# Shared expert by plain fp32 products, beside scatters written out batch by batch

## The chip, the cores and the metric

The kernel runs on one core of one Trainium2 chip. The metric is the device time of one execution in microseconds. TensorE multiplies matrices (PE in the profile, PEld its weight loads), VectorE (DVE), ScalarE (ACT) and GpSimd (POOL) work element by element, and SyncE (SP) issues most of the transfers. GpSimd also issues the indirect ones, which write or read rows at places that a list of indices names. The engines run side by side and wait for each other by semaphores.

## The reference

Two layers of gated cross attention and feed-forward over `x`, 32 batches of 256 rows of 256 features, all in fp32. The part that the change touches is the feed-forward of the first layer, a mixture of 16 experts with a shared expert beside it:

```python
x = x + tanh(g_ffn[0]) * L0_ffn(layernorm(x))
# L0_ffn, with x the normalised rows:
scores = sigmoid(x @ gate_weight.T);  topk_w, topk_idx = top_k(scores, 2)
y      = sum over the two experts e of  w_e * ((silu(x @ We_gate[e]) * (x @ We_up[e])) @ We_down[e])
shared = (silu(x @ Ws_gate) * (x @ Ws_up)) @ Ws_down          # 256 -> 256 (twice) -> 256
return y + shared
```

Every row goes through the shared expert, and through two of the sixteen.

## The kernel before

The kernel is written engine by engine: each stage has one program per engine, the programs of all stages stand one behind the other on that engine, and the order on every engine is written out by hand. The stages are: first attention with the router's statistics (0 to about 440), routing (to 541), shared expert and scatters (541 to 714), the expert tiles (716 to 960), second attention, and the second feed-forward.

In the shared stage the unit is a batch (256 rows, two tiles of 128), 32 of them. `slots` unrolls the first and last turns and puts the rest into a hardware loop. GpSimd's program alone is a plain Python loop over the 32 batches, in both kernels. For batch i:

- VectorE's `norm` normalises the batch's rows into the row buffer `xb[i % 4]` (L1250). It waits until the scatters that last read this buffer have landed (`sent`).
- GpSimd sends each of the two row tiles to its two expert slots in DRAM, four indirect transfers (L1202).
- TensorE's `turn` transposes the rows (L1356, four transpositions). ScalarE copies the result with rounding to fp32r (`xsTh`, L1317), VectorE subtracts it from the exact one (`xsTl`, L1256).
- TensorE's `gate_up` multiplies (L1369): two projections, two halves of 128 columns, two halves of the contraction, and three products for each: high by high, low by high, high by low. An fp32 product is thus put together from three in the faster format fp32r; that is 24 products.
- ScalarE applies silu (`sg`, L1323), VectorE multiplies by the up projection (`hs`, L1264), ScalarE rounds (`hsh`, L1329), VectorE takes the low part (`hsl`, L1268).
- TensorE's `down` multiplies again, 12 products (L1380), and VectorE adds the result to `x` (`residual`, L1274).

TensorE's order in a turn is `turn(i + 2)`, `gate_up(i + 1)`, `down(i)`. VectorE's is `low_x(i + 2)`, `gated(i + 1)`, `residual(i)`, `low_h(i + 1)`, `norm(i + 4)`. The weights' high and low parts are made in the first attention: ScalarE's two casts (L775, L776) and GpSimd's two subtractions (L1047, L1048).

SyncE loads the expert weights in this stage, each load released by a count of `xb`. The first expert tile's load (L1429) waits for all scatters' landing and for the last residual. The expert stage (`turn`, `gate_up`, `turn_h`, `down` at L1446, L1465, L1474, L1480) has plain fp32 products of the same column count; there are 144 tiles. GpSimd makes the ternary weights of the last feed-forward (L1217 to L1219) behind its last scatter.

The second attention begins with ScalarE's two casts `wh` (L744), VectorE takes the low parts `wl` from them (L908), and TensorE needs both in its projections.

Of the kernel before, what the change touches and what calls it, by code (L numbers as in the profile page):

```python
# [18 lines left out]
F32 = mybir.dt.float32  # L19
# [70 lines left out]
def build(nc, a, out):  # L90

    ctx = ExitStack()
    with ctx:
# [59 lines left out]

        w_sgu = w1r[:, 0, :].rearrange("p (k u n) -> p k u n", k=2, u=2)
        w_sdn = w1r[:, 1, 0:2 * D].rearrange("p (k n) -> p k n", k=2)
        w_sguh, w_sgul = (mb(n, [P, 2, 2, INTER_S], F32R) for n in ("w_sguh", "w_sgul"))
        w_sdnh, w_sdnl = (mb(n, [P, 2, D], F32R) for n in ("w_sdnh", "w_sdnl"))
        hot = mb("hot", [P, TOPK, TILES, E])
        zeros = mb("zeros", [P, MT_TILES * D // BATCH // 8])

# [133 lines left out]
        def attention(L):  # L294
# [75 lines left out]
            def _(sp):  # L370
# [14 lines left out]
                def load(i, r):  # L385
                    par = r % 2
                    if par == 0:
                        if not early(i, 4):
                            wait(sp, q("v_mm"), i - 2)
                        sp.dma_start(ctx2[r // 2][:],  # L390
                                     a["ctxT"].rearrange("(k p) n -> p k n", p=P)[:, :, bass.ds(i * CTX, 2 * CTX)]
                                     ).then_inc(S(q(f"ctx_in{r // 2}")), 16)
                    if L == 0 and there(i + 2):
                        wait(sp, q("bn"), 2 * (i + 1))
                        load_x(i + 2, par)
                    if L == 0:
                        if early(i, 1):
                            sp.wait_ge(S("zeros"), 1)
                            for u, n in enumerate(("Ws_gate", "Ws_up")):
                                sp.dma_start(w_sgu[:, :, u], a[n].rearrange("(k p) n -> p k n", p=P)  # L400
                                             ).then_inc(S("moe_in"), 16)
                            sp.dma_start(w_sdn, a["Ws_down"].rearrange("(k p) n -> p k n", p=P)
                                         ).then_inc(S("moe_in"), 16)
                            sp.dma_start(w2r[:], a["w2T"].rearrange("(c p) n -> p c n", p=P)).then_inc(S("ffn_in"), 16)
                            sp.dma_start(cw[:], a["conv_w"]).then_inc(S("ffn_in"), 16)
                            sp.dma_start(cb[:], a["conv_b"]).then_inc(S("ffn_in"), 16)
                        elif last(i, BATCH - 1):
                            sp.wait_ge(S("ws_low"), 1)
                            sp.dma_start(w1r[:], a["w1T"].rearrange("(k p) n -> p k n", p=P)).then_inc(S("ffn_in"), 16)
                        rows = MT_TILES * D // BATCH  # L410
                        sp.dma_start(slot_x.rearrange("(p t) d -> p (t d)", p=P)[:, bass.ds(rows * i, rows)],
                                     repeat(zeros[:], [[0, 8], [1, rows // 8]])).then_inc(S("zero_out"), 16)
# [255 lines left out]
            def _(act):  # L668
# [68 lines left out]
                def router_keep(i):  # L737
                    wait(act, "logit_mm", i + 1)
                    act.activation(logits[:, bass.ds(TPB * i, TPB), :].rearrange("p a b -> p (a b)"), banks[3][:, 0:TPB * E],
                                   ACT.Copy).then_inc(S("logits"), 1)  # L740

                wait(act, q("w_in"), 64)
                for n, w in enumerate((0, 3)):
                    act.activation(wh[:, n], w_att[:, w], ACT.Copy).then_inc(S(q("wh")), 1)  # L744
# [2 lines left out]
                def body(i, r):  # L747
# [24 lines left out]
                        router_keep(i - 2)  # L772
                    if router and early(i, 1) and i == 0:
                        act.wait_ge(S("moe_in"), 16 * 3)
                        act.activation(w_sguh[:], w_sgu, ACT.Copy).then_inc(S("ws_high"), 1)  # L775
                        act.activation(w_sdnh[:], w_sdn, ACT.Copy).then_inc(S("ws_high"), 1)  # L776
                turns(act, body)


# [193 lines left out]
            def _(pool):  # L973
# [58 lines left out]
                def body(i, r):  # L1032
                    par = r % 2
                    if combine and there(i + 4):
                        gather(i + 4, par)
                    if there(i + 3):
                        rsqrt(i + 3)
                    if there(i + 2):
                        spread(i + 2, par)
                    if router and there(i - 2):  # L1040
                        keep(i - 2, par)
                        router_rsqrt(i - 2)
                    if router and there(i + 2):
                        add_bias(i + 2)
                    if router and early(i, 1) and i == 0:
                        pool.wait_ge(S("ws_high"), 2)
                        pool.tensor_tensor(w_sgul[:], w_sgu, w_sguh[:].bitcast(F32), ALU.subtract)  # L1047
                        pool.tensor_tensor(w_sdnl[:], w_sdn, w_sdnh[:].bitcast(F32), ALU.subtract).then_inc(S("ws_low"), 1)  # L1048
                turns(pool, body)


# [126 lines left out]

        SENDS = 4
        xb = [bb(f"xb{i}", [P, TPB, D]) for i in range(SENDS)]  # L1180
        xsTh, xsTl = ([bb(f"{n}{i}", [P, 2, SEQ], F32R) for i in (0, 1)] for n in ("xsTh", "xsTl"))
        sg = bb("sg", [P, 2, SEQ])
        hs = bb("hs", [P, 2, SEQ])
        hsh, hsl = bb("hsh", [P, 2, SEQ], F32R), bb("hsl", [P, 2, SEQ], F32R)

        def flat(t):
            return t[:].rearrange("p k n -> p (k n)")
# [35 lines left out]
        def _(dve):  # L1223
# [27 lines left out]
                                            stat_r[:, bass.ds(TPB * i + t, 1)], ALU.subtract, ALU.mult)  # L1251
                ins.then_inc(S("xb"), 1)

            def low_x(i, par):
                wait(dve, "xsT", i + 1)
                dve.tensor_tensor(flat(xsTl[par]), bk(par, 0)[:], flat(xsTh[par]).bitcast(F32),  # L1256
                                  ALU.subtract).then_inc(S("xsTl"), 1)

            def gated(i, par):
                wait(dve, "sg", i + 1)  # L1260
                wait(dve, "su_mm", i + 1)
                if not early(i, 1):
                    wait(dve, "hsl", i)
                dve.tensor_tensor(flat(hs), flat(sg), bk(par, 2)[:], ALU.mult).then_inc(S("hs"), 1)  # L1264

            def low_h(i, par):
                wait(dve, "hsh", i + 1)
                dve.tensor_tensor(flat(hsl), flat(hs), flat(hsh).bitcast(F32), ALU.subtract).then_inc(S("hsl"), 1)  # L1268

            def residual(i, par):  # L1270
                wait(dve, "sd_mm", i + 1)
# [7 lines left out]
            for r in range(SENDS):  # L1279
                norm(r, r)  # L1280
            weight_means()
            low_x(0, 0)
            low_x(1, 1)
            tiles_experts()
            gated(0, 0)
            low_h(0, 0)

            def body(i, r):

                par = r % 2  # L1290
                left = BATCH - i if isinstance(i, int) else BATCH
                if left > 2:
                    low_x(i + 2, par)
                if left > 1:
                    gated(i + 1, 1 - par)
                residual(i, par)
                if left > 1:
                    low_h(i + 1, 1 - par)
                if left > SENDS:
                    norm(i + SENDS, r)  # L1300
            slots(dve, BATCH, body, unroll=SENDS)
# [2 lines left out]
        def _(act):  # L1304
# [8 lines left out]
            def high_x(i, par):  # L1313
                wait(act, "xsT_mm", i + 1)
                if not early(i, 2):
                    wait(act, "su_mm", i - 1)
                act.activation(flat(xsTh[par]), bk(par, 0)[:], ACT.Copy).then_inc(S("xsT"), 1)  # L1317

            def silu(i, par):
                wait(act, "sgt_mm", i + 1)  # L1320
# [1 line left out]
                    wait(act, "hs", i)  # L1322
                act.activation(flat(sg), bk(par, 1)[:], ACT.Silu).then_inc(S("sg"), 1)  # L1323

            def high_h(i, par):
                wait(act, "hs", i + 1)
                if not early(i, 1):
                    wait(act, "sd_mm", i)
                act.activation(flat(hsh), flat(hs), ACT.Copy).then_inc(S("hsh"), 1)  # L1329

            high_x(0, 0)
            high_x(1, 1)
            silu(0, 0)
            high_h(0, 0)

            def body(i, par):
                left = BATCH - i if isinstance(i, int) else BATCH
# [1 line left out]
                    high_x(i + 2, par)  # L1339
                if left > 1:  # L1340
                    silu(i + 1, 1 - par)
                    high_h(i + 1, 1 - par)
            slots(act, BATCH, body)

        @part("tensor")
        def _(pe):
            pe.wait_ge(S("slotted"), 1)
            pe.wait_ge(S("ws_low"), 1)

            def turn(i, r):  # L1350
                wait(pe, "xb", i + 1)
                if not early(i, 2):
                    wait(pe, "xsTl", i - 1)
                for t in range(TPB):
                    for k in range(2):
                        mm = pe.transpose(bk(r % 2, 0)[:, k * SEQ + t * P:k * SEQ + (t + 1) * P],  # L1356
# [1 line left out]
                mm.then_inc(S("xsT_mm"), 1)  # L1358

            def gate_up(i, par):  # L1360
                wait(pe, "xsTl", i + 1)
                passes = [(w_sguh, xsTh[par]), (w_sguh, xsTl[par]), (w_sgul, xsTh[par])]
                for u in range(2):
                    if not early(i, 2):
                        wait(pe, ("sg", "hs")[u], i - 1)
                    for h in range(2):
                        for n, (w_, x_) in enumerate(passes):
                            for k in range(2):
                                mm = pe.matmul(bk(par, 1 + u)[:, h * SEQ:(h + 1) * SEQ], w_[:, k, u, h * P:(h + 1) * P],  # L1369
                                               x_[:, k, :], start=n == 0 and k == 0, stop=n == 2 and k == 1)  # L1370
                    mm.then_inc(S(("sgt_mm", "su_mm")[u]), 1)

            def down(i, par):
                wait(pe, "hsl", i + 1)
                if not early(i, 2):
                    wait(pe, "xs_out", i - 1)
                for t in range(TPB):
                    for n, (h_, w_) in enumerate([(hsh, w_sdnh), (hsl, w_sdnh), (hsh, w_sdnl)]):
                        for k in range(2):
                            mm = pe.matmul(bk(par, 3)[:, t * D:(t + 1) * D], h_[:, k, t * P:(t + 1) * P],  # L1380
                                           w_[:, k, :], start=n == 0 and k == 0, stop=n == 2 and k == 1)
                mm.then_inc(S("sd_mm"), 1)

            turn(0, 0)
# [647 lines left out]
```

## Time and profile before

| | |
|---|---|
| median of 3 runs | 1853.4 us (1849.9 to 1858.35) |
| profiled execution | 1859.39 us |
| its span on the core | 1857.6 us |
| mean granted TensorE clock | 0.943 of full speed |
| TensorE busy over the span | 1602.5 us (86%) |
| VectorE | 1325.1 us (71%) |
| ScalarE | 1014.4 us (55%) |
| GpSimd | 849.0 us (46%) |

The busy shares are means over stages with different limits. Durations of matmuls overlap, since they are pipelined: what a matmul takes from TensorE is read from the start of one record to the start of the next, not from its own duration. An fp32 product stands as two records, an fp32r product as one.

### The profile page before, as it was taken

To read this page: it belongs to the slowest core of one execution; us is meant where nothing else is said; L and a number is where in the kernel's file an instruction comes from. 1 tells how busy PE (TensorE), PEld (TensorE's weight loads), DVE (VectorE), ACT (ScalarE), POOL (GpSimd) and SP (SyncE) were. 2 spreads that over 40 slices of the span, in tenths; PEclk is the share of its full clock that TensorE was granted. 3 is DMA by queue.
4 is the path that set the end of the run, shared out by engine and by line. 5 is a ranking of instruction groups with operands and counts; after the bars stand their busy time and mean duration, and the time that the engine had idled before them with its cause. 6 is when DMAs were issued, how large, how long until landed. Compare 5 with 4: busy or idle time off the path is not lost.

```text
span 1857.6 us, 45080 instructions
## 1 busy us (share of the span) xinstructions
PE 1602.5 (86%) x15095; PEld 1283.9 (69%) x15096; DVE 1325.1 (71%) x3243; ACT 1014.4 (55%) x1632; POOL 849.0 (46%) x1024
## 2 busy tenths in 40 slices
PE   5999999999749998999967999999994677787787
PEld 4677777777539897888855777777773466666665
DVE  3677777776497664555546787878774699999986
ACT  2565665665413332333323555555553688888895
POOL 2434334334127778000025556555631676766762
PEclk7999999999759999999986999999998699999998
DMA  5222222231004444555541111111100000000001
GB/s 172 59 64 59 69 73 58 62 86 43 1 24 151 162 146 126 157 157 158 158 126 49 43 53 49 40 44 49 52 12 1 0 18 24 23 17 22 23 24 35
DMA packets 123149, 125.02 MB, mean 67 GB/s; under 512 B 12096, under 2 KB 112448, under 8 KB 123072
## 3 DMA queue, kind: packets, MB, share of 16 engines
q1 hardware_dynamic: 110784, 90.42, 16.5%
q0 software_dynamic: 12288, 33.57, 5.6%
q8 instruction: 48, 0.79, 0.2%
q14 instruction: 29, 0.24, 0.0%
HBM read 61.03 MB, written 62.91 MB: 67 GB/s over the span
## 4 chain that ended last, share of the span: by engine, by line
PE 60%; ACT 13%; DVE 12%; POOL 8%; issue 6%; DMA 1%; SPq 0%; ACTq 0%; DVEq 0%; POOLq 0%
PE psum L515 7%; PE psum L1465 7%; PE psum L524 7%; POOL slot_x L1202 7%; PE psum L560 6%; ACT prob L715 5%; PE psum L464 5%; PE psum L537 3%; PE psum L451 3%; PE psum L1480 3%; PE psum L1912 3%; PE psum L482 3%; ACT q L1760 2%; PE psum L1446 2%; DVE cv L1665 2%
## 5 line engine op out<-in xcount | busy, mean ns | idle before, releaser
L715 ACT ACTIVATE prob<-psum 77x2048 f32<-77x2048 f32 x128 | 239.9, 1874 | 129.1 <-PE psum L515 129.1
L864 DVE TENSOR_REDUCE mx<-psum 128x8 f32<-128x616 f32 x256 | 204.4, 798 | 103.8 <-PE psum L482 100.8
L1859 POOL TENSOR_TENSOR cv<-cv,left 128x512 f32<-128x512 f32 x128 | 162.7, 1286 | 87.9 <-DVE cv L1665 87.9
L1202 POOL DMA_INDIRECT slot_x<-xb,slot x128 | 131.5, 1027 | 79.4 <-DVE xb L1250 41.0
L981 POOL TENSOR_TENSOR rstd<-var,half_neg 128x2 f32<-128x2 f32 x64 | 45.8, 715 | 266.3 <-DVE var L810 266.3
L998 POOL TENSOR_TENSOR kBh<-kTh,cst 128x308 fp32r<-128x308 f32 x128 | 87.0, 699 | 145.2 <-ACT kTh L682 64.4
L1465 PE MATMUL psum<-w_gu,xeT 128*128 x576 | 152.4, 387 | 0.0
L1912 PE MATMUL psum<-xqh,w1q 128*128 128x512 f32 x256 | 94.5, 452 | 56.0 <-DVE cv L1665 49.4
L1028 POOL DMA_INDIRECT yg<-slot_y,idx x128 | 126.7, 990 | 34.3 <-issue 34.2
L524 PE MATMUL psum<-prob,vt 77*32 77x256 f32 x2048 | 127.2, 390 | 5.5 <-ACT prob L715 4.1
L1540 DVE TENSOR_TENSOR he<-ge,psum 128x128 f32<-128x128 f32 x144 | 41.5, 288 | 122.4 <-ACT ge L1531 122.4
L1465 PEld LDWEIGHTS psum<-w_gu,xeT 128*128 128x128 f32 x576 | 107.3, 191 | 23.5 <-issue 10.3
L482 PE MATMUL psum<-kBh,qh 64*128 64x308 f32 x512 | 107.6, 417 | 16.2 <-DVE mx L864 10.9
L1531 ACT ACTIVATE ge<-psum 128x128 f32<-128x128 f32 x144 | 39.9, 277 | 142.7 <-PE psum L1465 142.7
L1770 ACT ACTIVATE left<-psum,cw 128x510 f32<-128x510 f32 x128 | 89.2, 697 | 49.4 <-PE psum L1912 44.0
L722 ACT ACTIVATE oR<-psum 128x512 f32<-128x512 f32 x128 | 76.4, 597 | 67.7 <-PE psum L524 67.7
L482 PEld LDWEIGHTS psum<-kBh,qh 64*128 64x128 f32 x512 | 49.2, 189 | 83.6 <-issue 58.1
L1665 DVE SCALAR_TENSOR_TENSOR cv<-psum,cw,cv 128x510 f32<-128x510 f32 x128 | 93.9, 742 | 15.8 <-ACT cv L1771 14.6
L1771 ACT ACTIVATE cv<-psum,cb,cw 128x512 f32<-128x512 f32 x128 | 101.0, 789 | 0.0
L977 POOL MEMSET mx<- 128x256 f32 x2 | 0.6, 313 | 219.1 <-DMA slot_y<-ye 219.1
L524 PEld LDWEIGHTS psum<-prob,vt 77*32 77x32 f32 x2048 | 60.9, 111 | 53.0 <-ACT prob L715 15.7
L1912 PEld LDWEIGHTS psum<-xqh,w1q 128*128 128x128 f32 x256 | 43.2, 200 | 76.3 <-DVE cv L1665 62.8
(236 smaller groups left out, 4813.7 us busy)
## 6 DMA issues: line engine op xcount, KB each, us to landing
slot_x<-zeros SPq DMA_DIRECT2D x32, 576.0 KB, 4.5
xe<-slot_x SPq DMA_DIRECT2D x144, 128.0 KB, 2.0
slot_y<-ye SPq DMA_DIRECT2D x144, 128.0 KB, 1.7
x<-in_x SPq DMA_DIRECT2D x32, 256.0 KB, 3.0
out<-x SPq DMA_DIRECT2D x32, 256.0 KB, 2.1
ctx<-in_ctxT SPq DMA_DIRECT2D x32, 154.0 KB
slot_x<-xb,slot POOLq DMA_INDIRECT x128, 2.4
w_dn<-in_We_down SPq DMA_DIRECT2D x2, 1024.0 KB, 6.0
```

The source lines that it names most:

```text
L482: mm = pe.matmul(pair[:, 512 * g:512 * g + 4 * CTX], qh[par][rows, hf, t * P:(t + 1) * P], kBh[par][rows, hf].rearrange("p s k -> p (s k)" ...
L515: mm = pe.matmul(banks[j][0:CTX, r * SEQ:(r + 1) * SEQ], w_, m_, start=n == 0, stop=n == 3)
L524: mm = pe.matmul(banks[r // 2][32 * c:32 * (c + 1), r % 2 * SEQ:(r % 2 + 1) * SEQ], vt[0:CTX, par, 4 * r + c, :], prob[0:CTX, 4 * r + c, : ...
L560: mm = pe.matmul(pj[:, t * D:(t + 1) * D], o_[:, k, t * P:(t + 1) * P], w_[:, 1, k, :], start=n == 0 and k == 0, stop=n == 2 and k == 1)
L715: act.activation(prob[0:CTX, HH * hf:HH * (hf + 1), :].rearrange("p h n -> p (h n)"), row_banks[0:CTX, :], ACT.Exp, scale=DK ** -0.5).then ...
L864: dve.tensor_reduce(mx[:, t, :].rearrange("p (g s r) -> p g s r", g=2, s=2)[:, :, :, 2 * hf:2 * hf + 2], pair.rearrange("p (g c) -> p g c" ...
L1028: pool.indirect_dma_start(yg[par][:, n, :], None, slot_y[:], bass.IndirectOffsetOnAxis(ap=idx[par][:, n:n + 1], axis=0)).then_inc(S(f"yg{p ...
L1202: pool.indirect_dma_start(slot_x[:], bass.IndirectOffsetOnAxis(ap=slot[:, k, TPB * i + t:TPB * i + t + 1], axis=0), xb[r][:, t, :], None). ...
L1465: mm = pe.matmul(bk(r % 2, 1)[:, 0:2 * INTER], xeT[r % 2][:, k, :], weights_of(w_gu[:, k], register), start=k == 0, stop=k == 1)
L1665: dve.scalar_tensor_tensor(cv[par][:, c, :, 0:SEQ - 1], h_bank(c)[:, :, 1:SEQ], cw[:, c, 2:3], cv[par][:, c, :, 0:SEQ - 1], ALU.mult, ALU. ...
L1859: pool.tensor_tensor(o, o, left[:, c, :, :].rearrange("p b n -> p (b n)"), ALU.add).then_inc(S("conv"), 1)
L1912: mm = pe.matmul(banks[1 + c % 2][:], w1q[:, k, c * P:(c + 1) * P], part_[:, k, :, :].rearrange("p b n -> p (b n)"), start=n == 0 and k == ...
```

## The change

The shared expert is computed by plain fp32 products.

- The weights are no longer split: one fp32 copy of each (`w_sguk`, `w_sdnk`), by ScalarE. GpSimd's two subtractions go. SyncE's load of `w1T` and TensorE's start of the stage wait for ScalarE's casts.
- ScalarE's copy of the transposed rows stays, in fp32 (`xsT`), and `low_x`, `high_h` and `low_h` go. `hs` gets two buffers, and `gated` waits for the down products of two batches earlier.
- `gate_up` has 8 fp32 products instead of 24 in fp32r, `down` 4 instead of 12.
- In the second attention, ScalarE waits for all 144 expert outputs before its two casts. The smaller weight tiles move the buffers that are laid out behind them.

The diff, cut to its core:

```diff
-        w_sguh, w_sgul = (mb(n, [P, 2, 2, INTER_S], F32R) for n in ("w_sguh", "w_sgul"))
-        w_sdnh, w_sdnl = (mb(n, [P, 2, D], F32R) for n in ("w_sdnh", "w_sdnl"))
+        w_sguk = mb("w_sguk", [P, 2, 2, INTER_S])
+        w_sdnk = mb("w_sdnk", [P, 2, D])
...
-                            sp.wait_ge(S("ws_low"), 1)
+                            sp.wait_ge(S("ws_high"), 2)
...
+                if L == 1:
+                    act.wait_ge(S("ye"), MT_TILES)
                 wait(act, q("w_in"), 64)
...
-                        act.activation(w_sguh[:], w_sgu, ACT.Copy).then_inc(S("ws_high"), 1)
-                        act.activation(w_sdnh[:], w_sdn, ACT.Copy).then_inc(S("ws_high"), 1)
+                        act.activation(w_sguk[:], w_sgu, ACT.Copy).then_inc(S("ws_high"), 1)
+                        act.activation(w_sdnk[:], w_sdn, ACT.Copy).then_inc(S("ws_high"), 1)
...
-                    if router and early(i, 1) and i == 0:
-                        pool.wait_ge(S("ws_high"), 2)
-                        pool.tensor_tensor(w_sgul[:], w_sgu, w_sguh[:].bitcast(F32), ALU.subtract)
-                        pool.tensor_tensor(w_sdnl[:], w_sdn, w_sdnh[:].bitcast(F32), ALU.subtract).then_inc(S("ws_low"), 1)
...
-        xsTh, xsTl = ([bb(f"{n}{i}", [P, 2, SEQ], F32R) for i in (0, 1)] for n in ("xsTh", "xsTl"))
+        xsT = [bb(f"xsT{i}", [P, 2, SEQ]) for i in (0, 1)]
         sg = bb("sg", [P, 2, SEQ])
-        hs = bb("hs", [P, 2, SEQ])
-        hsh, hsl = bb("hsh", [P, 2, SEQ], F32R), bb("hsl", [P, 2, SEQ], F32R)
+        hs = [bb(f"hs{i}", [P, 2, SEQ]) for i in (0, 1)]
...
-                if not early(i, 1):
-                    wait(dve, "hsl", i)
-                dve.tensor_tensor(flat(hs), flat(sg), bk(par, 2)[:], ALU.mult).then_inc(S("hs"), 1)
+                if not early(i, 2):
+                    wait(dve, "sd_mm", i - 1)
+                dve.tensor_tensor(flat(hs[par]), flat(sg), bk(par, 2)[:], ALU.mult).then_inc(S("hs"), 1)
...
-            low_x(0, 0)
-            low_x(1, 1)
             tiles_experts()
             gated(0, 0)
-            low_h(0, 0)
...
-                passes = [(w_sguh, xsTh[par]), (w_sguh, xsTl[par]), (w_sgul, xsTh[par])]
...
-                        for n, (w_, x_) in enumerate(passes):
-                            for k in range(2):
-                                mm = pe.matmul(bk(par, 1 + u)[:, h * SEQ:(h + 1) * SEQ], w_[:, k, u, h * P:(h + 1) * P],
-                                               x_[:, k, :], start=n == 0 and k == 0, stop=n == 2 and k == 1)
+                        for k in range(2):
+                            mm = pe.matmul(bk(par, 1 + u)[:, h * SEQ:(h + 1) * SEQ], w_sguk[:, k, u, h * P:(h + 1) * P],
+                                           xsT[par][:, k, :], start=k == 0, stop=k == 1)
...
-                    for n, (h_, w_) in enumerate([(hsh, w_sdnh), (hsl, w_sdnh), (hsh, w_sdnl)]):
-                        for k in range(2):
-                            mm = pe.matmul(bk(par, 3)[:, t * D:(t + 1) * D], h_[:, k, t * P:(t + 1) * P],
-                                           w_[:, k, :], start=n == 0 and k == 0, stop=n == 2 and k == 1)
+                    for k in range(2):
+                        mm = pe.matmul(bk(par, 3)[:, t * D:(t + 1) * D], hs[par][:, k, t * P:(t + 1) * P],
+                                       w_sdnk[:, k, :], start=k == 0, stop=k == 1)
```

## Rows read from the trace of the kernel before

**Rows 1.** The chain of waits, 520 to 760: start, duration, what.
```profile
542.80 1.41 POOL slot_x L1202
...
712.03 2.40 DMA slot_x<-xb,slot
714.58 2.01 DMA xe<-slot_x
```

**Rows 2.** The page's groups: busy and mean ns of one, idle before, releaser.
```profile
L1202 POOL DMA_INDIRECT slot_x<-xb,slot x128 | 131.5, 1027 | 79.4 <-DVE xb L1250 41.0
```

**Rows 3.** Waits, 540 to 740: total, times, longest.
```profile
POOL slot_x L1202 <- issue: 38.4, 126, 0.3
...
DVE xb L1250 <- DMA slot_x<-xb,slot: 20.0, 8, 5.8
...
PE psum L1356 <- DVE xb L1250: 16.1, 5, 7.6
```

**Rows 4.** Timeline of TensorE's products, late: start, duration, engine, line, count, idle before.
```profile
693.52 0.48 PE L1369 MATMUL psum<-xsTh,w_sguh 128*128 128x256 f32 x2
...
698.17 0.48 PE L1369 MATMUL psum<-xsTh,w_sguh 128*128 128x256 f32 x2
...
702.49 0.40 PE L1369 MATMUL psum<-xsTh,w_sguh 128*128 128x256 f32 x2
...
706.46 0.39 PE L1380 MATMUL psum<-w_sdnl,hsh 128*128 128x256 f32 x2
```

**Rows 5.** Timeline, the shared stage's last products and residual.
```profile
709.68 0.39 PE L1380 MATMUL psum<-w_sdnl,hsh 128*128 128x256 f32 x2
...
710.11 0.88 DVE L1274 SCALAR_TENSOR_TENSOR x<-psum,tg,x 128x256 f32<-128x256 f32 x2 [1.75 <-PE psum L1380]
```

**Rows 6.** Timeline of TensorE in the expert stage.
```profile
803.22 1.03 PE L1465 MATMUL psum<-w_gu,xeT 128*128 x4
804.09 0.27 PE L1474 MATMUL psum<-cst,he 128*128 128x128 f32 x1
...
804.41 0.60 PE L1480 MATMUL psum<-w_dn,heT 128*128 x2
804.85 1.03 PE L1465 MATMUL psum<-w_gu,xeT 128*128 x4
```

**Rows 7.** Timeline, the shared stage's first copy and first products.
```profile
543.16 0.60 ACT L1317 ACTIVATE xsTh<-psum 128x512 fp32r<-128x512 f32 x1 [32.74 <-PE psum L1356]
...
545.08 0.79 PE L1369 MATMUL psum<-xsTh,w_sguh 128*128 128x256 f32 x2 [1.16 <-DVE xsTl L1256]
```

**Rows 8.** Windows: busy (count) of PE, PEld, DVE, ACT, POOL; PEclk, DMA share, GB/s.
```profile
545.00:549.90 4.90, 4.83 (x22) 4.83 (x23) 4.87 (x4) 1.44 (x2) 4.29 (x3) 0.50 0.19 64
760.00:860.00 100.00, 100.00 (x541) 84.00 (x540) 52.28 (x181) 38.77 (x120) 0.00 (x0) 1.00 0.52 157
```

**Rows 9.** Timeline, TensorE's next transpositions after a late landing.
```profile
608.13 1.08 PE L1356 MATMUL psum<-cst,xb 128*128 128x128 f32 x4 [1.90 <-DVE xb L1250]
```

**Rows 10.** Timeline, from the last experts into the second attention.
```profile
957.30 1.14 ACT L744 ACTIVATE wh<-w_att 128x512 fp32r<-128x512 f32 x2
...
958.76 0.95 DVE L1553 COPY ye<-psum 128x256 f32<-128x256 f32 x2 [0.31 <-PE psum L1480]
...
974.38 1.30 DVE L908 TENSOR_TENSOR wl<-w_att,wh 128x512 fp32r<-128x512 f32 x2
```

**Rows 11.** Timeline of GpSimd in the first attention.
```profile
58.87 2.38 POOL L1047 TENSOR_TENSOR w_sgul<-w1r,w_sguh 128x1024 fp32r<-128x1024 f32 x1 [3.72 <-ACT w_sdnh L776]
...
63.44 1.36 POOL L998 TENSOR_TENSOR kBh<-kTh,cst 128x308 fp32r<-128x308 f32 x2 [0.28 <-PE psum L515]
```

**Rows 12.** Timeline, three scatter-stage rows of GpSimd and VectorE.
```profile
702.44 0.96 POOL L1202 DMA_INDIRECT slot_x<-xb,slot  x1 [0.30 <-issue]
...
703.48 0.68 DVE L1268 TENSOR_TENSOR hsl<-hs,hsh 128x512 fp32r<-128x512 f32 x1
...
703.70 1.29 POOL L1202 DMA_INDIRECT slot_x<-xb,slot  x1 [0.30 <-issue]
```

More of the change, by code:

```diff
@@ L1252, in norm @@
                 ins.then_inc(S("xb"), 1)
[L1254 to L1257, printed above, removed]
             def gated(i, par):
@@ L1261, in gated @@
                 wait(dve, "su_mm", i + 1)
-                if not early(i, 1):
-                    wait(dve, "hsl", i)
-                dve.tensor_tensor(flat(hs), flat(sg), bk(par, 2)[:], ALU.mult).then_inc(S("hs"), 1)
-            def low_h(i, par):
-                wait(dve, "hsh", i + 1)
-                dve.tensor_tensor(flat(hsl), flat(hs), flat(hsh).bitcast(F32), ALU.subtract).then_inc(S("hsl"), 1)
+                if not early(i, 2):
+                    wait(dve, "sd_mm", i - 1)
+                dve.tensor_tensor(flat(hs[par]), flat(sg), bk(par, 2)[:], ALU.mult).then_inc(S("hs"), 1)
             def residual(i, par):
@@ L1291, in body @@
                 left = BATCH - i if isinstance(i, int) else BATCH
-                if left > 2:
-                    low_x(i + 2, par)
                 if left > 1:
@@ L1296, in body @@
                 residual(i, par)
-                if left > 1:
-                    low_h(i + 1, 1 - par)
                 if left > SENDS:
@@ L1316, in high_x @@
                     wait(act, "su_mm", i - 1)
-                act.activation(flat(xsTh[par]), bk(par, 0)[:], ACT.Copy).then_inc(S("xsT"), 1)
+                act.activation(flat(xsT[par]), bk(par, 0)[:], ACT.Copy).then_inc(S("xsT"), 1)
             def silu(i, par):
@@ L1323, in silu @@
                 act.activation(flat(sg), bk(par, 1)[:], ACT.Silu).then_inc(S("sg"), 1)
[L1325 to L1329, printed above, removed]
             high_x(0, 0)
@@ L1333, in _ @@
             silu(0, 0)
-            high_h(0, 0)
             def body(i, par):
@@ L1341, in body @@
                     silu(i + 1, 1 - par)
-                    high_h(i + 1, 1 - par)
             slots(act, BATCH, body)
@@ L1347, in _ @@
             pe.wait_ge(S("slotted"), 1)
-            pe.wait_ge(S("ws_low"), 1)
+            pe.wait_ge(S("ws_high"), 2)
             def turn(i, r):
@@ L1352, in turn @@
                 if not early(i, 2):
-                    wait(pe, "xsTl", i - 1)
+                    wait(pe, "xsT", i - 1)
                 for t in range(TPB):
@@ L1360, in gate_up @@
             def gate_up(i, par):
-                wait(pe, "xsTl", i + 1)
-                passes = [(w_sguh, xsTh[par]), (w_sguh, xsTl[par]), (w_sgul, xsTh[par])]
+                wait(pe, "xsT", i + 1)
                 for u in range(2):
@@ L1366, in gate_up @@
                     for h in range(2):
-                        for n, (w_, x_) in enumerate(passes):
-                            for k in range(2):
-                                mm = pe.matmul(bk(par, 1 + u)[:, h * SEQ:(h + 1) * SEQ], w_[:, k, u, h * P:(h + 1) * P],
-                                               x_[:, k, :], start=n == 0 and k == 0, stop=n == 2 and k == 1)
+                        for k in range(2):
+                            mm = pe.matmul(bk(par, 1 + u)[:, h * SEQ:(h + 1) * SEQ], w_sguk[:, k, u, h * P:(h + 1) * P],
+                                           xsT[par][:, k, :], start=k == 0, stop=k == 1)
                     mm.then_inc(S(("sgt_mm", "su_mm")[u]), 1)
             def down(i, par):
-                wait(pe, "hsl", i + 1)
+                wait(pe, "hs", i + 1)
                 if not early(i, 2):
```

## The prediction

> **What bounds the kernel now.** All numbers are microseconds of the profiled execution unless marked otherwise. The chain of waits, cut to the stretch in which the shared expert is computed while GpSimd writes the token rows to their expert slots, says what ends it: scatter after scatter on GpSimd from 542.80, the last at 712.03 with 2.40 to its landing, then the load of the first expert tile at 714.58 [rows 1]. The page has 128 scatters with a mean of 1.027 [rows 2], and 0.30 of issue stands before 126 of them [rows 3]. From the first start to the last, 127 steps took 169.2, which is 1.33 a step and 5.33 for one batch of four. This pace is what the stage lasts by.
>
> TensorE does not set it. It waited 16.1 in all for normalised rows, and VectorE in turn waited 20.0 for scatters to land, since a row buffer is free again only then [rows 3]. TensorE's own pace shows where it never waits: the gate products of one batch begin at 693.52, the next at 698.17, the third (no transpositions in between) at 702.49. The first cycle is 4.65. The 36 products from 702.49 on are over near 706.69 (706.46 and two spacings), so 4.20 or 0.117 each, and four transpositions cost 4.65 - 4.20 = 0.45 [rows 4]. 32 cycles of 4.65 are 149, against 169 on GpSimd. Its last pair of products begins at 709.68 and the last residual (VectorE, 0.88) ends at 710.99 [rows 5], 3.4 before the last scatter has landed at 714.43. That 3.4 is all the cover that the shared expert has at its end.
>
> **The change, part by part.** *The products.* A batch goes from 36 products in fp32r (24 for gate and up, 12 for down) to 12 in fp32, of the same 256 columns. The shared stage of before has no fp32 product, but the expert stage has: fp32, stationary 128x128, moving 256 columns, and each stands as two matmul records. There four records run from 803.22 to 804.09 and two from 804.41 to 804.85, 1.31 for six; the tile behind it gives 1.29 by the same reading. The mean is 0.217 a record [rows 6]. One product is then 0.434, and it replaces three at 0.117 = 0.350. The new cycle is 12 x 0.434 + 0.45 = 5.66, above GpSimd's 5.33. So the bound passes to TensorE.
>
> *When TensorE starts.* Its first product, at 545.08, had waited 1.16 for VectorE's low part of x. That step is gone, and ScalarE's copy of the transposed x ends at 543.76, so the first product starts behind the transpositions, near 543.9 [rows 7]. The granted clock of the first products was 0.50 (the low level, 1.2 GHz) from 545 to 549.9 [rows 8]. TensorE now starts earlier and is then never idle, so it should be at the high level somewhere between 547 and 550: 3 to 6 of low level, in which half of the work is done, cost 1.5 to 3. I take 2.4, the loss of before (4.9 halved).
>
> *When TensorE ends.* 384 products at 0.434 are 166.7; 30 turns of transpositions (two are done already) at 0.45 are 13.5; with 543.9 and 2.4 the last record's slot ends at 726.5. Before, the last slot ended at 709.91, and the residual's end came 1.08 behind it [rows 5]. So the residual ends at 727.6, and SyncE's load, which left 0.15 behind the last landing, leaves at 727.7 instead of 714.58. The sum is +13.1.
>
> *Does TensorE wait in between?* The down products need the gated rows. Those took three passes (gated, then high part on ScalarE, then low part on VectorE) and take one now. The gate and up products of the next batch, 16 x 0.217 = 3.5, stand between and cover it. Row buffers: the landing before 608.13 idled TensorE for 1.90, because TensorE had caught up with the scatters [rows 9]. Its batch asked for the row near 606.2; at the new pace (first down products done near 555.4, eleven cycles of 5.66) it asks near 617.7, while GpSimd is no later. From batch to batch GpSimd draws 0.33 ahead, so I price all these waits at 0; if the cover were gone, one landing of 5.8 [rows 3] could cost some 2. GpSimd in turn is soon held by VectorE's order, since row buffer i+4 is filled behind residual i: its last scatter then starts four cycles behind residual 27's, still near 712, and the ternary weights behind it delay no one.
>
> *ScalarE's new wait*, for all 144 expert outputs, stands before the two casts of the second attention's weights. They ran at 957.30; the last output is copied at 959.71, so they end near 961. Queued behind them on ScalarE is work of the second attention alone, and VectorE reads the casts at 974.38 [rows 10]. Cost 0, covered by 13; uncovered 2.5. *GpSimd's two subtractions* in the first attention (the larger 2.38) go; the next operation that TensorE needs from GpSimd, at 63.44, had waited for TensorE by then, so 0 [rows 11], and 2 of gain if it had not. SyncE's load of the next weights waits for ScalarE's casts instead of these; the casts belong to the first batch's work and that load to the last batch's: 0.
>
> *A rule of the skill.* The rows show an fp32 product at 0.434 and an fp32r one at 0.117, a ratio of 3.7 [rows 4, 6]. The Trainium skill (FP8 and Floating Point Precision, section TensorE Precision Notes) says that true fp32 takes four passes through the array; with each pass as long as an fp32r product here, a product is 0.467, and the sum would be +26 instead of +13. The expert stage of this trace disagrees with that size.
>
> **Rivals.** *Fp32 products cost more here than with the experts.* An fp32r product has 0.117 in the shared stage, while scatters and weight transfers run beside it; that the same surroundings stretch the fp32 records is not excluded. Four steps of 0.117 are 0.467, 0.033 more for each of 384: +12.7, in all +26, 1879 on the median. For it speaks the analogy alone; against it, 0.217 a record with the transfer engines at 0.52 [rows 6, 8].
>
> *The scatters still end last.* If a record took under 0.203, the cycle would be under 5.33, and the stage would end with GpSimd as before: 1853.4. Against: every expert tile shows 0.215 or more.
>
> *Faster, by freed scatters.* Long scatters begin while VectorE subtracts the high part of the gated rows: 1.29 for the one at 703.70, inside 703.48 to 704.16, against 0.96 for the one at 702.44 [rows 12]. That subtraction, with both inputs in SBUF, is removed. The mean is 1.027 [rows 2], so all excess is 128 x 0.067 = 8.6, and the scatters could be over near 706. It decides only if TensorE's cycle is below 160.6 / 127 x 4 = 5.06, a record under 0.192. It gives 1853.4 - 8.6 = 1844.8. The Trainium skill (GPSIMD Engine Reference, its table of interfaces) has GpSimd contend with VectorE instructions that have two SBUF inputs; the rows agree, but by my sum GpSimd no longer sets the end.
>
> *The stage costs less than the sum.* The clock is granted sooner (-1), and a shorter idle time before the first expert tile leaves it at the high level (-2.4, as at the stage's start); with the spacing of the quicker tile, 0.215 (-1.5), that leaves +8, 1861.6.
>
> **How the numbers follow.** The profiled execution is 1859.39, 1.8 above its span; with +13.1 it would be 1872.5. The median of the runs shown is 1853.4, 6 lower (1849.9 to 1858.35). The step belongs to a single stage, so I add it to the median: 1866.5. Chances: the forecast and its small variants, 0.74; a small cost or none (the mild case, and scatters that end last), 0.15; dearer fp32 products, 0.07; freed scatters, 0.04. Half a per cent, about what a measurement of this kernel can tell from no change, is 9.3. That gives slower 0.8, same 0.16 and faster 0.04. The range is to hold the time eight times in ten: 1858 to 1876. It takes in the mild case and the bounds of start and clock, with the spread of the medians, and leaves out the other three rivals.
>
> **What would show it.** Right: 768 matmul records about 0.217 apart in the shared stage, cycles of 5.6 to 5.7, a chain of waits that runs through TensorE, hardly a wait of VectorE for landings, the first expert load near 728, few scatters over 1.2. Wrong: cycles under 5.33 or of 6.0, idle TensorE inside the stage, or first attention or experts changed by more than 2.

## The result, and the profile after

The changed kernel takes 1865.24 us (median of 6 runs, 1861.73 to 1872.96), beside 1853.76 for the kernel before in the same measurement. The ratio is 1.0066, with a 95% interval of 1.004 to 1.0092: slower by 0.66%, or by 11.5 us from median to median. A second measurement on another occasion gave 1.0065 (1.0045 to 1.0086). The forecast was 1866.5, with a range of 1858 to 1876.

The two profiled executions alone would not have shown this: 1861.73 after, 1859.39 before, only 2.3 apart. The stretch in question has to be cut out. From VectorE's first normalised row to the first load of the experts, the kernel before took 173.5 and the changed one 184.8, which is 11.3 more. The first attention and the routing ahead of it ended 6.5 earlier in this execution (534.6 against 541.1), and from that load to the end the kernel needed 1140.6 against 1143.0. Both are differences between executions, as the experiments below show.

The page's busy line and two of its groups answer to the table of the kernel before and to [rows 2]; the columns of a group are busy time and mean ns of one, then the idle time before with its releaser.

```profile
PE 1619.5 (87%) x14711; PEld 1283.5 (69%) x14712; DVE 1284.5 (69%) x3179; ACT 998.6 (54%) x1600; POOL 839.7 (45%) x1022
...
L1199 POOL DMA_INDIRECT slot_x<-xb,slot x128 | 125.8, 983 | 83.7 <-DVE xb L1247 48.7
...
L1340 PE MATMUL psum<-xsT,w_sguk 128*128 128x256 f32 x512 | 117.8, 384 | 0.0
```

VectorE lost 41 us of work and ScalarE 16, and neither was what the kernel waited for. The gate and up products are 512 records, two for each of 256 products. The scatters are shorter, 983 ns against 1027.

The chain of waits, in two pieces, answers to [rows 1, 4 and 5]: start, duration, what.

```profile
554.52 3.46 PE psum L1340 x16
557.98 1.73 PE psum L1350 x8
559.71 0.44 PE psum L1329 x4
560.14 3.46 PE psum L1340 x16
...
711.42 3.45 PE psum L1340 x16
714.88 3.47 PE psum L1350 x16
718.37 0.89 DVE x L1262 x2
719.34 0.34 SPq L1399
719.72 2.21 DMA xe<-slot_x
...
722.66 1.89 PE psum L1435 x4
```

Before, this chain was a list of scatters. Now it is TensorE without a gap (one turn as an example): 16 records of gate and up in 3.46, 8 of down in 1.73, four transpositions in 0.44, and the next batch 5.62 behind. At the end stands the residual, the load leaves at 719.34, and the experts' first products follow. The waits view of the stage (total, times, longest) answers to [rows 3].

```profile
POOL slot_x L1199 <- DVE xb L1247: 48.7, 14, 38.9
...
POOL slot_x L1199 <- issue: 35.0, 114, 0.5
...
PE psum L1329 <- DVE xb L1247: 7.6, 1, 7.6
```

TensorE's waits for normalised rows are down from 16.1 to the 7.6 ahead of its first transposition, and VectorE's 20.0 for landings are gone. In their place GpSimd waits for VectorE's row buffers: 13 times besides the first, 9.8 in all. It has become the one that is held back.

### The profile page after: what moved, and what is told of

It is laid out like the page before. It is cut to its first block, busy times and chain, and to the rows that moved or that the text cites. A ratio compares the mean times of both kernels' runs of the same rounds, so it can differ in the third digit from the quotient of the medians.

```text
span 1859.9 us, 44184 instructions
## 1 busy us (share of the span) xinstructions
PE 1619.5 (87%) x14711; PEld 1283.5 (69%) x14712; DVE 1284.5 (69%) x3179; ACT 998.6 (54%) x1600; POOL 839.7 (45%) x1022
## 4 chain that ended last, share of the span: by engine, by line
PE 69%; ACT 13%; DVE 12%; issue 4%; POOL 1%; DMA 1%; SPq 0%; ACTq 0%; DVEq 0%; POOLq 0%
PE psum L515 7%; PE psum L1435 7%; PE psum L524 7%; PE psum L1340 6%; PE psum L560 6%; ACT prob L715 5%; PE psum L464 5%; PE psum L451 3%; PE psum L1450 3%; PE psum L537 3%; PE psum L1882 3%; PE psum L1350 3%; PE psum L482 3%; ACT q L1730 2%; PE psum L1416 2%
## 5 line engine op out<-in xcount | busy, mean ns | idle before, releaser
L1199 POOL DMA_INDIRECT slot_x<-xb,slot x128 | 125.8, 983 | 83.7 <-DVE xb L1247 48.7
L1340 PE MATMUL psum<-xsT,w_sguk 128*128 128x256 f32 x512 | 117.8, 384 | 0.0
L1340 PEld LDWEIGHTS psum<-xsT,w_sguk 128*128 128x128 f32 x512 | 96.2, 193 | 12.4 <-ACT xsT L1298 0.3
```

What stands on the lines that cost most here:

```text
L1199: pool.indirect_dma_start(slot_x[:], bass.IndirectOffsetOnAxis(ap=slot[:, k, TPB * i + t:TPB * i + t + 1], axis=0), xb[r][:, t, :], None). ...
L1340: mm = pe.matmul(bk(par, 1 + u)[:, h * SEQ:(h + 1) * SEQ], w_sguk[:, k, u, h * P:(h + 1) * P], xsT[par][:, k, :], start=k == 0, stop=k == 1)
```

## The experiments

All times are against the kernel before on the same chip. The stage in the tables is cut from each profile as above, from the first normalised row to the first expert load. It is the sharper measure: the kernel before and the one with the extra wait alone both have 173.5, the changed kernel has 184.8 and 184.7 in its two profiles, while what lies before the stage varied between 533.2 and 541.1, and what lies behind between 1139.3 and 1147.7.

| kernel | ratio, 95% interval | stage | first to last scatter | scatters over 1.1 us |
|---|---|---|---|---|
| before | 1 | 173.5 | 169.2 | 17 |
| changed | 1.0066 (1.004 to 1.0092) | 184.8 | 169.7 | 2 |
| fp32r gate and up, fp32 down | 0.9971 (0.9952 to 0.9989) | 168.1 | 163.8 | 3 |
| low part from PSUM | 0.9967 (0.9949 to 0.9984) | 168.4 | 164.2 | 3 |
| one more product | 1.0129 (1.0092 to 1.0165) | 198.8 | 182.0 | 2 |
| two down products | 0.9969 (0.9949 to 0.9988) | 168.1 | 163.8 | 2 |
| fp32 gate and up, fp32r down | 1.0042 (1.0027 to 1.0058) | 178.7 | 169.4 | 28 |

The theory was that the longer of two cycles sets the stage, TensorE's or GpSimd's, and that TensorE's is the sum of its products. The rivals were that the changed kernel loses its time in some wait, that fp32 products cost their price wherever they are, and, for the scatters, that their length has nothing to do with VectorE.

**One more product.** A slope: if TensorE has no slack, a product more in each batch shows in full.

```diff
+                pe.matmul(bk(par, 3)[:, 0:D], hs[par][:, 0, 0:P], w_sdnk[:, 0, :], start=True, stop=True)
                 for t in range(TPB):
```

> The changed kernel with one more fp32 product in each batch (the first down product is made twice). Theory (TensorE alone sets the stage, no slack): 32 x 0.434 = 13.9 more than the changed kernel, cycle 5.62 + 0.43 = 6.05, so 25.4 over before, ratio 1.0137. Rival (the changed kernel loses its time in a wait for another engine, in which a product would hide): less than 5 more than the changed kernel, ratio under 1.009.

Measured: 1876.56, ratio 1.0129; the stage is 198.8, 14.0 over the changed kernel's 184.8, for 32 products, so 0.44 each. The chain of waits shows where it went:

```profile
605.10 3.46 PE psum L1340 x16
608.55 0.43 PE psum L1348 x2
608.98 1.73 PE psum L1351 x8
610.71 0.44 PE psum L1329 x4
611.15 0.86 PE psum L1340 x4
```

The added product is the second row, 0.43, and the batch takes 6.05 instead of 5.62. Nothing hides it. The rival of a wait, in which the product would have disappeared, falls.

**Two down products.** The other way, until TensorE is no longer the longer one.

```diff
                 for t in range(TPB):
-                    for k in range(2):
-                        mm = pe.matmul(bk(par, 3)[:, t * D:(t + 1) * D], hs[par][:, k, t * P:(t + 1) * P],
-                                       w_sdnk[:, k, :], start=k == 0, stop=k == 1)
+                    mm = pe.matmul(bk(par, 3)[:, t * D:(t + 1) * D], hs[par][:, 0, t * P:(t + 1) * P],
+                                   w_sdnk[:, 0, :], start=True, stop=True)
```

> The changed kernel with two of the four down products left out (the second half of the contraction of the shared expert's last product is missing). Theory: TensorE's cycle is 5.62 - 0.87 = 4.75, under GpSimd's 5.07, so the scatters end the stage, and they are the freed ones: 6 under before, ratio 0.997. Rival A (freed scatters are an effect of their being held back, not of the subtraction that went): scatters pace 1.33 again, ratio 1.000. Rival B (TensorE's clock or another wait is what costs, not the count of products): still over before, ratio 1.004 or more.

Measured: 1849.25, ratio 0.9969, stage 168.1. Taking away 0.87 a batch (28 in all) made the stage only 16.7 shorter, since from there on the scatters ended it, and they ended it 5.4 sooner than before. That is the third rival of the prediction come true for a kernel whose TensorE is light enough. Two scatters are over 1.1 here, so it was not their being held back in the changed kernel that made them short.

**Low part from PSUM.** This is the kernel before; one operand of VectorE's subtraction moves from SBUF to PSUM. TensorE's next up products into that PSUM bank therefore wait for the subtraction instead of for `hs`.

```diff
-                dve.tensor_tensor(flat(hsl), flat(hs), flat(hsh).bitcast(F32), ALU.subtract).then_inc(S("hsl"), 1)
+                dve.tensor_tensor(flat(hsl), bk(par, 2)[:], flat(hsh).bitcast(F32), ALU.subtract).then_inc(S("hsl"), 1)
...
-                        wait(pe, ("sg", "hs")[u], i - 1)
+                        wait(pe, ("sg", "hsl")[u], i - 1)
```

> The kernel before, but the low part of the gated rows subtracts from the up projection in PSUM instead of from the gated rows in SBUF (so the shared expert's low part is not the right one), same length, one SBUF input instead of two. Theory (two SBUF inputs on VectorE stretch a scatter that starts meanwhile): scatters over 1.1 fall from 17 to a few, mean step from 1.33 to about 1.28, 6 faster, ratio 0.997. Rival (the stretch has another cause, as landings or the code of the scatter itself): 17 long scatters stay, ratio 1.000.

Measured: 1848.72, ratio 0.9967, stage 168.4. The scatters' group of this kernel, against [rows 2]:

```profile
L1202 POOL DMA_INDIRECT slot_x<-xb,slot x128 | 126.4, 988 | 77.3 <-DVE xb L1250 39.0 <-issue 38.4
```

The mean falls from 1027 to 988 ns, and 17 long scatters become 3. VectorE does the same number of passes of the same size, each still 0.68. What stretched the scatters is therefore the pass that reads both inputs from SBUF. The rows show how. In [rows 12] the subtraction ends at 704.16, and the scatter that began inside it ends at 704.99, 0.83 later. The timelines, two rows of the kernel before and then two of this one:

```profile
545.53 2.54 DVE L1235 TENSOR_TENSOR past<-cst,ends 1x2304 f32<-1x2304 f32 x1
545.78 3.13 POOL L1202 DMA_INDIRECT slot_x<-xb,slot  x1 [0.30 <-issue]
...
651.16 0.68 DVE L1268 TENSOR_TENSOR hsl<-psum,hsh 128x512 fp32r<-128x512 f32 x1
651.35 0.96 POOL L1202 DMA_INDIRECT slot_x<-xb,slot  x1 [0.30 <-issue]
```

In the kernel before, 19 scatters begin more than 0.03 inside a VectorE pass with two SBUF inputs, 18 beside the subtraction and one beside `past`, and every one of them ends 0.83 or 0.84 behind the end of that pass. So such a scatter is not slowed in proportion: it is held until the pass is over, and its length follows from where in the pass it began. With one input in PSUM a scatter that begins 0.19 inside the pass takes its plain 0.96. The longest scatter of every kernel, 3.1 to 3.2, has the same cause: it stands beside `past`, which the change leaves in place.

This also agrees with what the Trainium skill states (GPSIMD Engine Reference, its table of interfaces): GpSimd shares its SBUF interface with VectorE and contends with instructions that have two SBUF inputs.

**The down products alone in fp32.** One half of the change: it keeps TensorE under GpSimd and removes that pass. Gate and up stay as in the kernel before (`w_sguh`, `w_sgul`, `xsTh`, `xsTl`, `low_x`). ScalarE's new wait is in this kernel and in the next one; it is measured alone further down. Against the kernel before:

```diff
...
+        w_sdnk = mb("w_sdnk", [P, 2, D])
+        hs = [bb(f"hs{i}", [P, 2, SEQ]) for i in (0, 1)]
...
-            high_h(0, 0)
...
-            low_h(0, 0)
...
+                    for k in range(2):
+                        mm = pe.matmul(bk(par, 3)[:, t * D:(t + 1) * D], hs[par][:, k, t * P:(t + 1) * P],
+                                       w_sdnk[:, k, :], start=k == 0, stop=k == 1)
```

> Only half of the change: the down products are plain fp32 (4 for 12), the gate and up products stay 24 in fp32r with the low part of x; the rounding and the low part of the gated rows go. My theory (TensorE's cycle against GpSimd's, the longer one sets the stage; and the subtraction with two SBUF inputs stretches scatters): TensorE's cycle is 24 x 0.117 + 4 x 0.434 + 0.45 = 4.99, GpSimd's is 4 x 1.268 = 5.07, the mean step of scatters 33 to 64 of the changed kernel, which run free. GpSimd ends the stage, 127 steps and one long first one (2.2) give 163.2 instead of 169.2: about 6 faster than the kernel before, ratio 0.997. Rival A (scatters keep their pace, the subtraction is innocent): 0 against before, ratio 1.000. Rival B (any fp32 product in this stage brings its cost, whatever the cycle): 4 products for 12 cost (1.74 - 1.40) x 32 = 11 more than before, ratio 1.006.

Measured: 1850.77, ratio 0.9971, below 1 with its whole interval. It is faster than the kernel before, and so than the changed one. The chain of waits near its end, and below it one line of the waits view (total, times, longest):

```profile
668.12 2.83 PE psum L1354 x24
670.95 1.73 PE psum L1364 x8
672.67 0.44 PE psum L1341 x4
673.11 2.83 PE psum L1354 x24
...
679.72 0.96 POOL slot_x L1202
...
697.44 0.96 POOL slot_x L1202
698.71 2.41 DMA slot_x<-xb,slot
701.26 2.09 DMA xe<-slot_x
...
POOL slot_x L1202 <- DVE xb L1250: 39.9, 4, 38.9
```

24 fp32r products in 2.83 (0.118 each), 4 fp32 ones in 1.73 and four transpositions in 0.44 give the 4.99 that was expected (668.12 to 673.11), and from 679.72 on the chain is scatters. Ahead of that it runs through TensorE: the row buffer that GpSimd waited for there is filled behind a residual. The two cycles, 4.99 and 5.07, lie close together, and GpSimd was held three times besides its first wait, 1.0 in all. The ratio that was expected if every fp32 product costs its price, 1.006, falls. The gain is that of the subtraction that goes, for the kernel with the low part from PSUM has it too, without any fp32 product. The rows also show the two kinds of product side by side in one stage: 0.118 and 0.432.

**The gate and up products alone in fp32.** The other half. The down products stay as in the kernel before, with `hsh` and `hsl`, the rounding and the low part; against it:

```diff
...
+        w_sguk = mb("w_sguk", [P, 2, 2, INTER_S])
+        xsT = [bb(f"xsT{i}", [P, 2, SEQ]) for i in (0, 1)]
...
+                        for k in range(2):
+                            mm = pe.matmul(bk(par, 1 + u)[:, h * SEQ:(h + 1) * SEQ], w_sguk[:, k, u, h * P:(h + 1) * P],
+                                           xsT[par][:, k, :], start=k == 0, stop=k == 1)
```

> The other half of the change: gate and up products in plain fp32 (8 for 24), the down products stay 12 in fp32r with the rounding and the low part of the gated rows. Theory (the longer of two cycles sets the stage): TensorE's cycle is 5.62 - 4 x 0.432 + 12 x 0.117 = 5.29, GpSimd's, with the subtraction of two SBUF inputs still there, 4 x 1.317 = 5.27. From the first normalised row to the first expert load: 2.9 + 2.0 (low clock) + 32 x 5.29 - 0.9 + 1.1 = 174.4 against 173.5 before, so about +1, ratio 1.0005. Rival A (each fp32 product adds its cost to the time whatever the cycle): 8 x 0.432 - 24 x 0.117 = 0.65 a batch, 21 more, ratio 1.011. Rival B (the low part of x, not that of the gated rows, is what stretches scatters): 6 faster, ratio 0.997.

Measured: ratio 1.0042 (1.0027 to 1.0058) where 1.0005 was expected, stage 178.7 where 174.4 was: a miss by 4.3. Rival A with 1.011 and rival B with 0.997 are off by more. The cycle itself is right: gate products begin at 640.67, 645.98 and 651.25, 5.31 and 5.27 apart. That is nearly GpSimd's own cycle, so the subtraction meets a scatter at the same place in batch after batch: 25 of the 28 long scatters are 1.16 to 1.23. The miss lies behind the last cycle, in this timeline (start, duration, engine, line, operands, idle before):

```profile
708.35 0.40 PE L1370 MATMUL psum<-w_sdnl,hsh 128*128 128x256 f32 x2
...
708.87 1.98 POOL L1218 TENSOR_SCALAR w1r<-w1r,wscale 128x2048 f32<-128x2048 f32 x1
709.57 1.83 DVE L1264 TENSOR_TENSOR hsl<-hs,hsh 128x512 fp32r<-128x512 f32 x1
...
711.45 0.79 PE L1370 MATMUL psum<-w_sdnh,hsh 128*128 128x256 f32 x2 [2.71 <-DVE hsl L1264]
712.04 0.63 PE L1370 MATMUL psum<-w_sdnh,hsl 128*128 128x256 f32 x2
712.47 0.63 PE L1370 MATMUL psum<-w_sdnl,hsh 128*128 128x256 f32 x2
...
713.75 0.63 PE L1370 MATMUL psum<-w_sdnl,hsh 128*128 128x256 f32 x2
```

The last batch's down products wait for the rounding and the low part, with nothing to stand between. The kernel before had the same wait, 1.57, under the cover of the last scatters. Here there is no such cover. The low part takes 1.83. It is the only one of the 32 that is stretched (the others took 0.68 to 0.69) and the only one with GpSimd's ternary weights beside it; no run takes them away. The 12 products then run at the low level of the clock, granted 0.50, two in 0.43. TensorE is idle for 2.87 (708.58 to 711.45), and its products take 2.73 (711.45 to 714.18) for what is 1.40 at the high level, 1.33 more. Together this is 4.2 of the 4.3. The sum of cycles needs the last batch's own chain added when it is TensorE that ends the stage.

**The new wait of ScalarE alone.**

```diff
+                if L == 1:
+                    act.wait_ge(S("ye"), MT_TILES)
                 wait(act, q("w_in"), 64)
```

> The kernel before with ScalarE's new wait for all 144 expert outputs alone. Theory (covered by 13): 0, ratio 1.000; in the trace the casts of the second attention's weights start about 2.5 later against the last expert output than before, and VectorE's low parts of them stand as far behind the last output as before, 15.6. Rival (the wait holds the second attention's start): the low parts and the first projections stand 2.5 later against the last output.

Measured: ratio 0.9999 (0.998 to 1.0018). The timeline answers to [rows 10]:

```profile
952.61 0.95 DVE L1555 COPY ye<-psum 128x256 f32<-128x256 f32 x2 [0.31 <-PE psum L1482]
953.60 1.15 ACT L746 ACTIVATE wh<-w_att 128x512 fp32r<-128x512 f32 x2 [2.35 <-DVE ye L1555]
...
968.20 1.29 DVE L910 TENSOR_TENSOR wl<-w_att,wh 128x512 fp32r<-128x512 f32 x2
```

The casts now start behind the last output, 2.45 later against its end than before. The low parts still stand 15.6 behind the start of that copy, as in [rows 10].

**GpSimd's subtractions kept in the changed kernel.**

```diff
+                    if router and early(i, 1) and i == 0:
+                        pool.wait_ge(S("ws_high"), 2)
+                        pool.tensor_tensor(w_sgul[:], w_sgu, w_sguk[:], ALU.subtract)
+                        pool.tensor_tensor(w_sdnl[:], w_sdn, w_sdnk[:], ALU.subtract).then_inc(S("ws_low"), 1)
```

> The changed kernel with GpSimd's two subtractions in the first attention kept (their results are used by nothing). Theory (they were hidden): the same as the changed kernel, ratio 1.0065 over the kernel before. Rival (their removal gave up to 3.7 back in the first attention, which hid a part of the shared stage's cost): ratio 1.0085, and the first attention longer by 2 to 4 in the trace.

Measured: ratio 1.006 (1.0038 to 1.0082), stage 184.9. On GpSimd the next operation that TensorE needs still waits for TensorE:

```profile
56.48 2.37 POOL L1051 TENSOR_TENSOR w_sgul<-w1r,w_sguk 128x1024 fp32r<-128x1024 f32 x1 [2.34 <-ACT w_sdnk L780]
58.81 1.29 POOL L1052 TENSOR_TENSOR w_sdnl<-w1r,w_sdnk 128x512 fp32r<-128x512 f32 x1
60.06 0.71 POOL L985 TENSOR_TENSOR rstd<-var,half_neg 128x2 f32<-128x2 f32 x1
61.07 1.36 POOL L1002 TENSOR_TENSOR kBh<-kTh,cst 128x308 fp32r<-128x308 f32 x2 [0.30 <-PE psum L517]
```

So their removal was worth nothing that can be seen. The interval leaves room for some 4 us either way; the row is the stronger evidence, and so is the spread ahead of the stage in the next experiment.

**The changed kernel again.**

> The changed kernel again, beside the others on this chip. Theory: the shared stage, from the first normalised row to the first expert load, takes 184.8 as in its first profile, 11.3 more than before, whatever time the first attention starts with; ratio 1.0062. Rival (the first profile's first attention, 6.6 shorter than before, is an effect of the change and the stage's cost is partly given back): first attention shorter again, ratio 1.003.

Measured: 1867.0, ratio 1.0065 (1.0045 to 1.0086), stage 184.7. What lies ahead of the stage took 536.3 here, 533.9 in the kernel with the wait alone, which is otherwise the kernel before, and 541.1 in the kernel before. The whole spread is there early: VectorE's ninth `mx` reduction begins at 61.2 in the kernel before and at 54.2 in the changed one, but also at 54.0 with the wait alone, which has GpSimd's subtractions, and at 60.7 with two down products, which has not. From there to the stage all profiles need 478.4 to 481.5. So the spread belongs to the execution and not to the change. Its cause stays open. The granted clock of the first 60 us is a candidate, 0.72 in the profile of before and 0.89 in that of after, but in the kernel with the subtractions kept it was 1.00, and the stage began at 540.2 all the same.

## Why the prediction was right

- *The bound passes to TensorE.* Right, and shown by the slope of 0.44 a product and by the chain of waits.
- *The cycle.* Predicted 5.66, measured 5.62: a product is 0.432 (3.46 / 8) against 0.434, and the transpositions 0.44 against 0.45. Over 32 batches this is 1.3 of the 1.8 by which the stage was predicted too long (from the first normalised row at 541.1 to 727.7, 186.6; measured 184.8). The row of the expert stage was the right one to take. The rival of dearer fp32 products falls: the fp32r products of the hybrid have 0.118 in the same stage, and the fp32 records are not stretched with them. The four passes that the Trainium skill states for true fp32 (FP8 and Floating Point Precision, TensorE Precision Notes) are not seen one by one, for a product stands as two records. Shared out over four, the 0.432 gives 0.108 a pass, which is an estimate. The rival went wrong where it gave each pass 0.117, the spacing of an fp32r product.
- *The start.* The first product began 2.7 behind the first normalised row (537.26 - 534.56), predicted 2.8 (543.9 - 541.1). The low clock cost 2.0 (5.48 for 16 records that take 3.46 later) against 2.4.
- *The end.* From the last slot (718.35) to the load (719.34) 1.0, predicted 1.2.
- *No waits in between.* Right: the waits view of the stage has none of TensorE's behind its first transposition, and none of VectorE for landings. GpSimd's last scatter began 171.4 behind the first normalised row, where "near 712" meant 170.9.
- *ScalarE's wait, GpSimd's subtractions, SyncE's wait.* Each at nothing, and the first two were measured alone at nothing.
- *Freed scatters.* The mechanism was right, as the experiments show, and so was the judgement that it does not decide here. Its price was too high: 8.6 took every scatter's excess, but 2.2 of that is the one long scatter beside `past`, which stays in every kernel, and 0.45 is the first scatter (1.41), which stays too. Measured, it is 5.1 to 5.4.
- *The mild case.* TensorE idled for less before the experts (3.15 against 6.57), but the clock was not left up: the granted clock was 0.52 from 721.9 to 724.6, and the experts' first four gate and up records took 1.89 (722.66), where four take 0.87 later [rows 6].
- *The size.* +13.1 was predicted for the profiled stage, 11.3 was measured there, and 11.5 between the medians. That the medians agree with the stage so closely is partly luck, since what lies outside the stage varied by some 8 between profiles.

## What to carry to other kernels

An fp32 product replaces three fp32r ones at about 1.23 times their TensorE time; whether that is a loss depends on which engine's cycle is the longer in that stage. Add up both cycles from record spacings, and convert only as many products as the slack holds: here a third of them cost nothing, and all of them made a loss of 0.7%. The gain of 0.3% with a third came from the subtraction that went with them, not from the products. When TensorE becomes the one that ends a stage, add the last batch's own chain and its low clock. And compare a stage by its own length in the two profiles, since what lies ahead of it and what lies behind it each varied by some 8, nearly as much as the change was worth.

## What the runs showed that was not expected

A VectorE subtraction of 0.68 us with both inputs in SBUF costs GpSimd's scatters 5 us over the stage (17 scatters over 1.1 us against 3); reading one of the two inputs from PSUM removes nearly all of that, in the otherwise unchanged kernel. A scatter that begins more than 0.03 inside such a pass ends 0.83 to 0.85 behind the pass's end in all the traces of this case (one scatter, begun in the last 0.01 of a pass, took its plain 0.96). So a short pass costs little and a long one, like `past` with 2.54, costs much. It seems to go the other way too: in the kernel before, the two subtractions that a scatter followed within 0.02 took 0.73 and 0.74, and their scatters were not held. Another subtraction took 1.83, beside a GpSimd operation over 2048 columns. No run took that operation away, so this direction is not shown by an experiment.
